# An adaLN transformer block on eight cores: the output bias matmuls behind attention unit 5, three copies issued by ScalarE, 34 warm-up matmuls

## The chip, the cores and the metric

One Trainium2 chip, all 8 cores, one launch. The metric is the time on the device in microseconds of the slowest core, the median over runs.

## What is computed

The input x has 4 batches of 1024 rows of 256. From a condition vector c come six modulation vectors per batch. Cut to what matters:

```
mod = silu(c) @ wmod                       # sa, ca, ga, sb, cb, gb; |ga|, |gb| at least 0.25
h   = layernorm(x) * (1 + ca) + sa
q, k, v = h @ W.T + b                      # 16 heads of 16
a   = softmax(causal(q @ k.T) / 16) @ v
x   = x + ga * (a @ Wo.T + bo)
h   = layernorm(x) * (1 + cb) + sb
w   = top-2 of softmax(h @ Wgate), normalised and summed
x   = x + gb * (h @ Wshared.T + w * (h @ Wexpert.T) + bias)
```

Everything is float32. The softmax's logits are wide, so scores are made from bfloat16 parts that add up to the float32 value.

## The kernel before

**Work per core.** Two cores share a batch: each has the 512 query rows of one parity, and computes keys and values for all 1024 rows. Everything comes in two halves c = 0, 1 (512 keys, 256 own queries each). Heads go in four groups t of four.

**Stages.** (1) Layer norm of the half's rows (`stats`, `norm`; VectorE, with the inverse root on GpSimd, L466). (2) `modc`: modulation columns, 16 matmuls of one column (L966). (3) `h`: eight transposes and the modulation on the way out of PSUM (ScalarE L577 for k = 0 of half 0, VectorE L737 for k = 1). (4) `qk c n`: projections, n = 0, 2 of K (4 matmuls of 512 columns, L1014), n = 1, 3 of Q (4 of 256, L1016); `v`: values (8 of 256, L1028). (5) K and Q are split into three bfloat16 parts: part 0 by ScalarE (`first_part`, L588), the others by VectorE in half 0, by GpSimd and ScalarE in half 1. For half 1 ScalarE copies the projection out twice (L594, L596). (6) `store c n part` (L396): SyncE (SP) copies each part by DMA into the stacked tensors `ks` and `qs`, three copies of part 0, two of part 1, one of part 2. (7) `score c t k` (L1032): a tile of logits on TensorE, whose row maximum VectorE takes (`maximum`, L757); `split` (L764) makes three parts of the maximum in five small steps, `m c t` transposes them, ScalarE copies them into rows of `qs` (L619). These tail rows, and those of `ks`, are filled beforehand: `k_tails` h = 0, 1 by ScalarE (L634), 2, 3 by VectorE (L867); `q_tails` 0 by VectorE (L875), 1 by ScalarE (L642). (8) 48 attention units u: `attend u` (L1066, four matmuls) with its exponentials on ScalarE (L610) and, where masked, a mask on GpSimd (L530); `weigh u` (L1084) times the values. (9) Output projection, second norm, gate and feed-forward.

**Order.** `ORDER` (L107) is one list written out by hand. Each engine walks it and does the steps that are its own, in this order. PSUM banks are given out in turn (`banks`, L218): six before `attend 0`, three beside the attention units, and a tile may be written once the bank's last tile has been taken (`claim`, L960). Which tile follows which in a bank so changes with the order.

**Around the change.** `bvo` (`value_bias`, L990) multiplies the value bias, spread over 128 rows, by Wo: 4 matmuls of 256 columns. It waits on `late_loaded` for all five late loads (`late_loads`, L413: the two bias rows, Wo, the feed-forward weights, Wgate, and the core's own rows into x1), which SP issues at `late`. VectorE adds its result to the bias row (L925), and GpSimd's `scale 0` (L507) waits for that. In the order `bvo` stands behind `qk 1 3` and ahead of `qk 1 2`, `m 0 0` and `attend 0`. `score c t 0` waits until both K and both Q stacks that it reads are complete (six copies each). `fill n` (L1163) issues `FILL[n]` matmuls of 256 columns that nobody reads; `fill 0` stands at the begin, ahead of `modc 0`.

Of the kernel before, what the change touches and what calls it, by code (L numbers as in the profile page):

```python
# [14 lines left out]
ACT = mybir.ActivationFunctionType  # L15
# [64 lines left out]
LAST_UNIT = {g: max(u for u, x in enumerate(UNITS) if NG * x[0] + x[1] == g) for g in range(GROUPS)}  # L80
NP_BUF = 4

FILL = (17, 5, 1, 3, 8, 1, 1, 12)

M_STEPS = 5

QK_ORDER = (("k", 0), ("q", 0), ("k", 1), ("q", 1))


def group(c, t):  # L90
    return NG * c + t


def masked_before(u):
# [10 lines left out]


ORDER = """  # L107
fill 0, silu, heads_rows, k_tails 0, k_tails 1, k_tails 2, stats 0, k_tails 3, norm 0 0, rstd 0 0, store 0 0 0,
    q_tails 0, q_tails 1, modc 0, h 0 0, h 0 1, drop_key, spread, part 0 0 1, part 0 0 2, store 0 0 1, store 0 0 2,
    store 0 1 0, part 0 1 1, store 0 1 1, store 0 1 2, fill 1,  # L110
    fill 2, part 0 1 2, part 0 2 1, stats 1, qk 0 0, rstd 0 1, qk 0 1, qk 0 2, part 0 2 2,
    norm 0 1, store 0 2 0, qk 0 3, store 0 3 0, store 0 2 1, part 0 3 1, store 0 2 2, gbc, v 0 0,
    v 0 1, modc 1, h 1 0, h 1 1, part 0 3 2, store 0 3 1, score 0 0 0, score 0 1 0, score 0 0 1, qk 1 0, v 1 0,
    store 0 3 2, late, store 1 0 0, store 1 0 1, qk 1 1, score 0 0 2, score 0 0 3, score 0 1 1,
    score 0 0 4, store 1 0 2, store 1 1 0, score 0 0 5, score 0 1 2, split 0 0 0, store 1 1 1, part 1 0 1, qk 1 3,
    part 1 0 2, part 1 1 1, bvo, qk 1 2, store 1 1 2, m 0 0, split 0 0 1, store 1 3 0, split 0 0 2, part 1 1 2,
    split 0 0 3, split 0 0 4, part 1 2 1, score 0 1 3, score 0 1 4, score 0 1 5, v 1 1, split 0 1 0,
    split 0 1 1,
attend 0, split 0 1 2, split 0 1 3, split 0 1 4, score 0 2 0, score 0 2 1, store 1 2 0, store 1 2 1,
attend 1, store 1 2 2, score 0 2 2, score 0 2 3,  # L120
attend 2, score 0 2 4, part 1 2 2,
attend 3, score 0 2 5, split 0 2 0, store 1 3 1, split 0 2 1, weigh 0, m 0 1, weigh 1, score 0 3 0, score 0 3 1,
    split 0 2 2, split 0 2 3, part 1 3 1,
attend 4, score 0 3 2, score 0 3 3, score 1 0 0, part 1 3 2, weigh 2, weigh 3,
attend 5,
attend 6, split 0 2 4, score 1 0 1, score 1 0 2, weigh 4, store 1 3 2, score 0 3 4, scale 0, scale 1, weigh 5,
    score 1 0 3, score 0 3 5,
attend 7, score 1 0 4, split 0 3 0, m 0 2, split 0 3 1, score 1 0 5, score 1 0 6, score 1 0 7,
# [110 lines left out]
def adaln_block(nc, x, xo, c_t, wmod, wq_t, wk_t, wv_t, wo_t, wse_t, wgate, bqkv_t, rows, drop_key, out):  # L239
    with ExitStack() as ctx:  # L240
# [153 lines left out]
        @block.sync  # L394
        def _(sp):
            def store(c, n, part):  # L396

                which, mt = QK_ORDER[n]
                heads = slice(mt * HT, (mt + 1) * HT)
                sp.wait_ge(part_ready[c][part], n + 1)  # L400


                for r, x in enumerate(K_PARTS if which == "k" else Q_PARTS):
                    if x == part:
                        rows_to = slice(r, ROWS, len(Q_PARTS))
                        to = ks[rows_to, heads, c * CK:(c + 1) * CK] if which == "k" else qs[rows_to, c, heads, :]
                        sp.dma_start(to, parts[c][n][:, part, :]).then_inc(stacked[c][n], 16)

            def store_out(i):
                taken(sp, ("ffn", i, 1))  # L410
                sp.dma_start(out[i * P:(i + 1) * P, :], res[:, i, :]).then_inc(out_stored, 16)

            def late_loads():  # L413
                sp.dma_start(bob_bc[:, :, :].rearrange("p n d -> p (n d)"), rows.to_broadcast([P, 2 * D])
                               ).then_inc(late_loaded, 16)
                sp.dma_start(wo[:, :, :], wo_t.rearrange("(k p) n -> p k n", p=P)).then_inc(late_loaded, 16)
                sp.dma_start(wse[:, :, :, :], wse_t.rearrange("(k p) (e n) -> p k e n", p=P, e=2)
                               ).then_inc(late_loaded, 16)
                sp.dma_start(wg[:, :, :], wgate.rearrange("(k p) n -> p k n", p=P)).then_inc(late_loaded, 16)
                sp.dma_start(x1[:, :, :], xo.rearrange("(i p) d -> p i d", p=P)).then_inc(late_loaded, 16)  # L420

            def load_x(j):
                sp.dma_start(xs[:, j:j + XN, :], x[j * P:(j + XN) * P, :].rearrange("(j p) d -> p j d", p=P)
                             ).then_inc(x_loaded[j // XN], 16)

            sp.dma_start(ct[:, :], c_t).then_inc(c_loaded, 16)
            wmv = wmod.rearrange("(k p) (m n) -> p k m n", p=P, m=6)
            for n in range(0, CJ, XN):
                load_x(n)
            sp.dma_start(wm[:, :, MOD_SA:MOD_CA + 1, :], wmv[:, :, MOD_SA:MOD_CA + 1, :]).then_inc(wm_loaded[0], 16)  # L430
            sp.dma_start(wk[:, :, :], wk_t.rearrange("(k p) n -> p k n", p=P)).then_inc(wk_loaded, 16)
            sp.dma_start(bqkv[:, :, :], bqkv_t.rearrange("p (w k) -> p w k", w=3)).then_inc(wk_loaded, 16)
            sp.dma_start(wq[:, :, :], wq_t.rearrange("(k p) n -> p k n", p=P)).then_inc(wq_loaded, 16)
            for n in range(CJ, NJ, XN):
                load_x(n)
            sp.dma_start(drop[M_ROW:ALL_ROWS, :], drop_key).then_inc(drop_loaded, 16)
            sp.dma_start(wv[:, :, :], wv_t.rearrange("(k p) n -> p k n", p=P)).then_inc(wv_loaded, 16)
            for m, n in ((MOD_GA, 1), (MOD_SB, 3)):
                sp.dma_start(wm[:, :, m:m + n, :], wmv[:, :, m:m + n, :]).then_inc(wm_loaded[1], 16)
            for what, *arg in PLAN:  # L440
                if what == "store":
                    store(*arg)
                elif what == "late":
                    late_loads()
                elif what == "out":
                    store_out(*arg)
            sp.wait_ge(out_stored, 16 * NI)
# [123 lines left out]
        def _(act):  # L571
# [16 lines left out]
            def first_part(c, n):  # L588
# [3 lines left out]
                wide = CK if which == "k" else CQ  # L592
                bank = bank_of(("qk", c, n))[:, 0:wide]
                act.activation(parts[c][n][:, 0, :], bank, ACT.Identity, bias=bias).then_inc(part_ready[c][0], 1)  # L594
                if c == 1:
                    act.activation(stage[n][:, :], bank, ACT.Identity, bias=bias).then_inc(tile_act, 1)  # L596

# [41 lines left out]
                               .to_broadcast([TAIL, NG, T]), ACT.Identity, bias=of_head[M_ROW:ALL_ROWS, h:h + 1]  # L639
                               ).then_inc(k_tailed_act, 1)  # L640

            def q_tails(c):  # L642
                act.activation(qs[M_ROW:ALL_ROWS, c, :, :],
                               blank[M_ROW:ALL_ROWS, 0:CQ].rearrange("p (o n) -> p o n", o=1)
                               .to_broadcast([TAIL, H, CQ]), ACT.Identity, bias=of_head[M_ROW:ALL_ROWS, HG:HG + 1]
                               ).then_inc(q_tailed[c], 1)

            act.wait_ge(c_loaded, 16)
            act.activation(ect[:, :], ct[:, :], ACT.Exp, scale=-1.0).then_inc(silu_step, 1)
            for what, *arg in PLAN:  # L650
                if what == "k_tails" and arg[0] < 2:
                    k_tails(*arg)
                elif what == "q_tails" and arg[0] == 1:
                    q_tails(*arg)
                elif what == "h" and taker((what, *arg)) == "act":
                    modulate(*arg)
                elif what == "h2" and taker((what, *arg)) == "act":
# [31 lines left out]
        def _(dve):  # L689
# [66 lines left out]

            def maximum(c, t, k):  # L757
                i, piece, h0, heads, key0, keys = MAX_TILES[c][k]
                tile_wait(dve, ("score", c, t, k))
                dve.tensor_reduce(mpart[:, t % 2, h0:h0 + heads, i - CI * c, piece],  # L760
                                  bank_of(("score", c, t, k))[:, 0:heads * keys].rearrange("p (h n) -> p h n", h=heads),
# [128 lines left out]
            for what, *arg in PLAN:  # L890
# [3 lines left out]
                    drop_slot()  # L894
                elif what == "k_tails" and arg[0] >= 2:
                    k_tails(*arg)
                elif what == "q_tails" and arg[0] == 0:
                    q_tails(*arg)
                elif what == "stats":
                    first_norm(*arg)  # L900
# [357 lines left out]
```

## Time and profile before

| | us |
|---|---|
| median of 2 runs | 146.43 (146.15 to 146.71) |
| the profiled execution, its own time | 145.14 |
| span of its slowest core (core 5) | 143.4 |
| spans of all cores | 139.3 to 143.4 |
| TensorE busy (share of the span) | 123.9 (86%) |
| VectorE | 93.3 (65%) |
| ScalarE | 79.1 (55%) |
| GpSimd | 49.2 (34%) |

The profile shows one execution. The span runs from a core's first to its last instruction; the device time is a little longer. Busy shares are averages over stages with different limits, so the stretches in the rows below say more.

### The profile page before, as it was taken

What the parts mean: (1) busy time and instruction counts of PE and PEld (TensorE: products, weight loads), DVE (VectorE), ACT (ScalarE), POOL (GpSimd) and SP (SyncE); (2) the same over time, 40 slices, a digit from 0 to 9 for tenths busy, and PEclk for the clock granted to TensorE, in tenths of its full rate; (3) what the DMA queues carried; (4) which work ended last, traced back from release to release, by engine and by line L of the source; (5) the groups of instructions that cost most, each with busy time, mean ns of one, the idle gap of its engine ahead of it and who ended that gap; (6) DMA issues with size and microseconds to landing.
All of it is one profiled execution on the core that took longest, in us unless ns stands there. A gap on an engine that the chain in (4) does not pass through costs nothing.

```text
span 143.4 us, 2768 instructions; the slowest of 8 cores (139.3 to 143.4 us)
## 1 busy us (share of the span) xinstructions
PE 123.9 (86%) x1008; PEld 79.1 (55%) x1008; DVE 93.3 (65%) x251; ACT 79.1 (55%) x113; POOL 49.2 (34%) x85
## 2 busy tenths in 40 slices
PE   2749999989910199999988999999999999999795
PEld 2449568946600155654434564454566568568594
DVE  3676489751550025899999997988679551534683
ACT  4999253233530007965646866876856897952120
POOL 6070001995540003268993310400223961040400
PEclk9975799968995559999999999999999999999999
DMA  3999236265289931622000000000000000110002
GB/s 91 174 268 332 87 103 155 59 162 154 83 183 270 186 80 34 170 75 55 2 2 5 0 5 0 0 0 5 0 0 7 0 0 5 35 39 5 0 0 73
DMA packets 12022, 10.40 MB, mean 73 GB/s; under 512 B 1642, under 2 KB 11114, under 8 KB 12010
## 3 DMA queue, kind: packets, MB, share of 16 engines
q1 hardware_dynamic: 12010, 10.24, 27.7%
q8 instruction: 8, 0.13, 0.4%
q14 instruction: 4, 0.03, 0.1%
HBM read 4.99 MB, written 0.52 MB: 38 GB/s over the span
## 4 chain that ended last, share of the span: by engine, by line
PE 72%; DVE 13%; issue 7%; DMA 5%; SPq 1%; POOL 1%; POOLq 0%
PE ps_o L1097 12%; DVE mpart L760 11%; PE ps_t L1080 10%; PE ps_x L1047 10%; PE ps_t L1014 6%; DMA wm<-wmod 5%; PE ps_x L1159 4%; PE ps_x L1053 3%; PE ps_x L1028 2%; PE ps_t L1028 2%; PE ps_x L975 2%; PE ps_t L1167 2%; PE ps_x L1003 2%; PE ps_x L996 1%; PE ps_x L1122 1%
## 5 line engine op out<-in xcount | busy, mean ns | idle before, releaser
L760 DVE TENSOR_REDUCE mpart<-ps_x 128x1 f32<-128x512 f32 (+1 forms) x75 | 48.1, 684 | 11.9 <-PE ps_x L1053 9.3
L616 ACT ACTIVATE probs<-ps_t 128x1024 f32<-128x1024 f32 (+3 forms) x48 | 37.7, 810 | 13.6 <-PE ps_t L1080 12.9
L1047 PE MATMUL ps_x<-ks,qs 109*128 109x512 bf16 (+1 forms) x89 | 26.9, 353 | 1.6 <-DVE mpart L760 0.9
L533 POOL TENSOR_SCALAR_AFFINE_SELECT probs<-probs 128x256 f32<-128x256 f32 x32 | 13.3, 418 | 38.3 <-ACT probs L616 38.1
L1097 PE MATMUL ps_o<-probs,v 128*17 128x256 f32 (+3 forms) x384 | 23.0, 330 | 0.2 <-POOL probs L533 0.2
L1080 PE MATMUL ps_t<-qs,ks 109*128 109x256 bf16 (+3 forms) x192 | 22.8, 246 | 0.0
L1080 PEld LDWEIGHTS ps_t<-qs,ks 109*128 109x128 bf16 x192 | 15.4, 98 | 8.1 <-issue 2.2
L594 ACT ACTIVATE parts<-ps_t,bqkv 128x512 bf16<-128x512 f32 (+1 forms) x5 | 3.2, 644 | 21.8 <-PE ps_t L1014 21.5
L1047 PEld LDWEIGHTS ps_x<-ks,qs 109*128 109x128 bf16 x89 | 7.9, 98 | 12.0 <-issue 4.9
L1053 PE MATMUL ps_x<-mask_b,ident_b 128*128 128x256 bf16 (+1 forms) x43 | 13.8, 320 | 0.0
L1097 PEld LDWEIGHTS ps_o<-probs,v 128*17 128x17 f32 x384 | 7.9, 96 | 9.5 <-issue 6.5
L470 POOL TENSOR_SCALAR ln_ve<-ln_mv_ 128x1 f32<-128x1 f32 (+1 forms) x6 | 1.7, 285 | 27.3 <-DVE ln_mv_ L705 27.3
L1167 PE MATMUL ps_t<-mask_b,ident_b 128*128 128x256 bf16 x48 | 8.1, 338 | 2.6 <-POOL mask_b L461 2.6
L996 PE MATMUL ps_x<-wo,bv_b 128*128 128x256 f32 x4 | 2.0, 667 | 9.6 <-issue 9.6
L1014 PE MATMUL ps_t<-ht,wk 128*128 128x512 f32 x16 | 9.5, 726 | 0.0
L622 ACT ACTIVATE qs<-ps_x 12x1024 bf16<-12x1024 bf16 x7 | 7.1, 1016 | 3.8 <-PE ps_x L1062 3.7
L484 POOL TENSOR_TENSOR rest<-stage,parts 128x512 f32<-128x512 f32 (+1 forms) x4 | 3.7, 914 | 15.4 <-ACT stage L596 15.4
L1167 PEld LDWEIGHTS ps_t<-mask_b,ident_b 128*128 128x128 bf16 x48 | 5.7, 121 | 4.4 <-POOL mask_b L461 2.6
L637 ACT ACTIVATE ks<-blank,of_head 13x4096 bf16<-13x4096 bf16 x2 | 7.3, 3694 | 0.8 <-POOL of_head L543 0.8
L925 DVE TENSOR_TENSOR bob_bc<-bob_bc,ps_x 128x256 f32<-128x256 f32 x1 | 0.4, 421 | 10.6 <-PE ps_x L996 10.6
L996 PEld LDWEIGHTS ps_x<-wo,bv_b 128*128 128x128 f32 x4 | 1.2, 324 | 10.2 <-issue 10.0
L475 POOL TENSOR_TENSOR ln_rs<-ln_ve,nhalf 128x2 f32<-128x2 f32 (+1 forms) x8 | 6.2, 780 | 0.5
(164 smaller groups left out, 200.0 us busy)
## 6 DMA issues: line engine op xcount, KB each, us to landing
ks<-parts SPq DMA_DIRECT2D x24, 128.0 KB, 2.4
qs<-parts SPq DMA_DIRECT2D x24, 64.0 KB, 2.0
xs<-x SPq DMA_DIRECT2D x4, 256.0 KB, 6.8
wm<-wmod SPq DMA_DIRECT2D x1, 768.0 KB, 8.4
wm<-wmod SPq DMA_DIRECT2D x1, 512.0 KB, 6.7
wse<-wse_t SPq DMA_DIRECT2D x1, 512.0 KB, 7.4
x<-xo SPq DMA_DIRECT2D x1, 512.0 KB, 11.7
out<-res SPq DMA_DIRECT2D x4, 128.0 KB, 1.8
```

The source lines that it names most:

```text
L475: pool.tensor_tensor(rstd[s][:, some], ve[s][:, some], nhalf[:, 0:min(n, XN)], ALU.pow).then_inc(ln_rstd[s][c], 1)
L533: pool.affine_select(out=pr, in_=pr, compare_op=ALU.is_ge, fill=0.0, base=1, pattern=[[0, HG], [2, OT]], channel_multiplier=-1).then_inc(m ...
L616: act.activation(probs[u % NP_BUF][:, :, 0:width], ps_t[u % 2][:, :, 0:width], ACT.Exp, scale=SCORE_SCALE).then_inc(exp_done, 1)
L622: act.activation(qs[M_ROW:M_ROW + MROWS, c, HG * t:HG * (t + 1), :], bank_of(("m", c, t)).bitcast(BF16)[M_ROW:M_ROW + MROWS, 0:CQ] .rearra ...
L637: act.activation(ks[M_ROW:ALL_ROWS, h:H:HG, :], blank[M_ROW:ALL_ROWS, :].rearrange("p (o n) -> p o n", o=1) .to_broadcast([TAIL, NG, T]), ...
L760: dve.tensor_reduce(mpart[:, t % 2, h0:h0 + heads, i - CI * c, piece], bank_of(("score", c, t, k))[:, 0:heads * keys].rearrange("p (h n) - ...
L1014: mm = pe.matmul(bank, wk[:, k, mt * P:(mt + 1) * P], keys, start=(k == 0), stop=(k == KT - 1))
L1047: mm = pe.matmul(bank[:, h * keys:(h + 1) * keys], qs[:, c, HG * t + h0 + h, q0:q0 + P], ks[:, HG * t + h0 + h, key0:key0 + keys], start=( ...
L1053: mm = pe.matmul(to, ident_b[:, :], mask_b[:, :].rearrange("p (o n) -> p o n", o=1) .to_broadcast([P, heads, 2 * P]), start=False, stop=True)
L1080: mm = pe.matmul(ps_t[u % 2][:, h, 0:width], ks[:, HG * t + h, j * P:(j + 1) * P], qs[:, c, HG * t + h, first:CQ], start=True, stop=True)
L1097: mm = pe.matmul(ps_o[32 * h:32 * h + DH + 1, first:CQ], v[:, j, HG * t + h, :], probs[u % NP_BUF][:, h, 0:width], start=(j == 0), stop=(u ...
L1167: pe.matmul(spare[:, 0:2 * P], ident_b[:, :], mask_b[:, :], start=True, stop=True)
```

## The change

`FILL[0]` becomes 34. `bvo` moves from between `qk 1 3` and `qk 1 2` to behind `attend 5`, and `qk 1 2` and `qk 1 3` change places. `k_tails 3` moves from ahead of `norm 0 0` to behind `modc 0`. `q_tails 1` moves from the head of the order to behind the splits that follow `attend 0`, and from ScalarE to VectorE. The three copies of part 0 of the first Q tile of half 0 (`store 0 1 0`) are issued by ScalarE, right after it has made that part, and no longer by SP. The first maximum of a group waits until VectorE's first two split steps of the group two before are done.

```diff
-FILL = (17, 5, 1, 3, 8, 1, 1, 12)
+FILL = (34, 5, 1, 3, 8, 1, 1, 12)
+FROM_ACT = ((0, 1, 0),)
...
-fill 0, silu, heads_rows, k_tails 0, k_tails 1, k_tails 2, stats 0, k_tails 3, norm 0 0, rstd 0 0, store 0 0 0,
-    q_tails 0, q_tails 1, modc 0, h 0 0, h 0 1, drop_key, spread, part 0 0 1, part 0 0 2, store 0 0 1, store 0 0 2,
+fill 0, silu, heads_rows, k_tails 0, k_tails 1, k_tails 2, stats 0, norm 0 0, rstd 0 0, store 0 0 0,
+    q_tails 0, modc 0, k_tails 3, h 0 0, h 0 1, drop_key, spread, part 0 0 1, part 0 0 2, store 0 0 1, store 0 0 2,
...
-    score 0 0 4, store 1 0 2, store 1 1 0, score 0 0 5, score 0 1 2, split 0 0 0, store 1 1 1, part 1 0 1, qk 1 3,
-    part 1 0 2, part 1 1 1, bvo, qk 1 2, store 1 1 2, m 0 0, split 0 0 1, store 1 3 0, split 0 0 2, part 1 1 2,
+    score 0 0 4, store 1 0 2, store 1 1 0, score 0 0 5, score 0 1 2, split 0 0 0, store 1 1 1, part 1 0 1, qk 1 2,
+    part 1 0 2, part 1 1 1, qk 1 3, store 1 1 2, m 0 0, split 0 0 1, store 1 3 0, split 0 0 2, part 1 1 2,
...
-attend 0, split 0 1 2, split 0 1 3, split 0 1 4, score 0 2 0, score 0 2 1, store 1 2 0, store 1 2 1,
+attend 0, split 0 1 2, split 0 1 3, split 0 1 4, q_tails 1, score 0 2 0, score 0 2 1, store 1 2 0, store 1 2 1,
...
-attend 5,
+attend 5, bvo,
...
         @block.sync
         def _(sp):
             def store(c, n, part):
+                if (c, n, part) in FROM_ACT:
+                    return
...
                 act.activation(parts[c][n][:, 0, :], bank, ACT.Identity, bias=bias).then_inc(part_ready[c][0], 1)
+                if (c, n, 0) in FROM_ACT:
+                    act.wait_ge(part_ready[c][0], n + 1)
+                    for r, x in enumerate(Q_PARTS):
+                        if x == 0:
+                            act.dma_start(qs[r:ROWS:len(Q_PARTS), c, mt * HT:(mt + 1) * HT, :], parts[c][n][:, 0, :]
+                                          ).then_inc(stacked[c][n], 16)
...
             def maximum(c, t, k):
                 i, piece, h0, heads, key0, keys = MAX_TILES[c][k]
+                if k == 0 and group(c, t) >= 2:
+
+                    dve.wait_ge(m_step[t % 2], M_STEPS * (group(c, t) // 2 - 1) + 2)
```

ScalarE's `q_tails` function goes, and VectorE's is called for both halves.

## Rows read from the trace of the kernel before

**Rows 1.** Chain of waits, core 5: start us, us, what.

```profile
28.98 0.69 issue
...
41.21 8.58 issue
...
55.82 1.73 PE ps_x L1028 x8
```

**Rows 2.** Chain of waits, core 4, 36 to 50 us.

```profile
40.60 5.25 issue
```

**Rows 3.** DMA issues of the page: count, KB each, median us to landing.

```profile
x<-xo SPq DMA_DIRECT2D x1, 512.0 KB, 11.7
```

**Rows 4.** Timeline, core 5, 38 to 58: start us, us, engine, line, operation.

```profile
38.01 1.91 SPq L420 DMA_DIRECT2D x<-xo  x1
...
39.08 1.06 PE L1016 MATMUL ps_x<-ht,wq 128*128 128x256 f32 x4
...
49.79 2.05 PE L996 MATMUL ps_x<-wo,bv_b 128*128 128x256 f32 x4 [9.64 <-issue]
...
51.88 0.42 DVE L925 TENSOR_TENSOR bob_bc<-bob_bc,ps_x 128x256 f32<-128x256 f32 x1 [10.60 <-PE ps_x L996]
...
52.74 0.20 DVE L786 TENSOR_TENSOR m<-mrest,m 128x8 bf16<-128x8 f32 x1
...
54.45 0.28 PE L1062 MATMUL ps_t<-ident_b,m 128*12 128x128 bf16 x2
...
57.39 0.60 PE L1080 MATMUL ps_t<-qs,ks 109*128 109x256 bf16 x4
```

**Rows 5.** Engines by stretch, core 5: columns as in the first line.

```profile
core 5: us, PE busy (x) PEld busy (x) DVE busy (x) ACT busy (x) POOL busy (x), PEclk, DMA share, GB/s
9.10:12.40 3.30, 3.30 (x17) 3.30 (x18) 2.58 (x6) 3.30 (x2) 1.48 (x2) 0.53 0.96 302
39.20:49.80 10.60, 0.96 (x6) 0.49 (x4) 2.08 (x5) 1.14 (x3) 1.88 (x3) 0.70 0.99 214
54.50:57.20 2.70, 2.70 (x17) 2.02 (x17) 1.97 (x4) 2.39 (x4) 1.16 (x1) 1.00 0.13 32
62.50:76.30 13.80, 12.48 (x124) 5.87 (x122) 13.77 (x30) 7.65 (x13) 11.70 (x17) 1.00 0.09 25
76.30:105.00 28.70, 28.70 (x319) 15.06 (x319) 24.54 (x57) 21.15 (x31) 4.65 (x12) 1.00 0.01 2
```

**Rows 6.** Timeline of VectorE from 54 us and of TensorE from 63.6, core 5.

```profile
58.46 3.68 DVE L760 TENSOR_REDUCE mpart<-ps_x 128x2 f32<-128x512 f32 x6 [0.54 <-PE ps_x L1053]
...
63.92 0.38 PE L1047 MATMUL ps_x<-ks,qs 109*128 109x512 bf16 x1
```

**Rows 7.** Timeline, core 5, the first 27 us.

```profile
2.61 3.60 PE L1167 MATMUL ps_t<-mask_b,ident_b 128*128 128x256 bf16 x17 [2.61 <-POOL mask_b L461]
...
7.84 1.36 DVE L870 TENSOR_SCALAR ks<-blank,of_head 13x4096 bf16<-13x4096 bf16 x1
...
8.20 2.38 POOL L475 TENSOR_TENSOR ln_rs<-ln_ve,nhalf 128x2 f32<-128x2 f32 x2
...
9.08 3.35 PE L975 MATMUL ps_x<-silu,wm 128*128 128x1 f32 x16 [2.86 <-DMA wm<-wmod]
...
10.69 3.69 ACT L643 ACTIVATE qs<-blank,of_head 13x4096 bf16<-13x4096 bf16 x1
11.38 1.29 DVE L876 TENSOR_SCALAR qs<-blank,of_head 13x4096 bf16<-13x4096 bf16 x1
...
14.28 0.81 DVE L737 TENSOR_SCALAR ht<-ps_x,modc 128x512 f32<-128x512 f32 x1 [1.35 <-PE ps_x L1003]
...
25.14 1.51 POOL L475 TENSOR_TENSOR ln_rs<-ln_ve,nhalf 128x2 f32<-128x2 f32 x2
```

**Rows 8.** SP's issues, then the DMA issues of 48.2 to 49.5 with their landing.

```profile
23.54 2.75 SPq L407 DMA_DIRECT2D qs<-parts  x1
...
48.23 0.60 SPq L407 DMA_DIRECT2D qs<-parts  x1
...
qs<-parts SPq DMA_DIRECT2D x1, 64.0 KB, 5.6
```

More of the change, by code:

```diff
@@ L640, in k_tails @@
                                ).then_inc(k_tailed_act, 1)
[L642 to L646, printed above, removed]
             act.wait_ge(c_loaded, 16)
@@ L652, in _ @@
                     k_tails(*arg)
-                elif what == "q_tails" and arg[0] == 1:
-                    q_tails(*arg)
                 elif what == "h" and taker((what, *arg)) == "act":
@@ L896, in _ @@
                     k_tails(*arg)
-                elif what == "q_tails" and arg[0] == 0:
+                elif what == "q_tails":
                     q_tails(*arg)
```

## The prediction, made blind

> **What bounds the kernel now.** I read the cores first (page heading), then the chain of waits, then the order of time around the longest wait, then engines by stretch. The spans lie within 3%, core 5 is the slowest, so the sum is made on it: 143.4 us of span, 145.14 us for the profiled execution. In its chain [rows 1] the reader is to see one piece that is no work: 8.58 us of "issue" from 41.21 to 49.79, in front of the output bias matmuls (bvo). Core 4 has the same piece with 5.25 us, beginning at 40.60 [rows 2], so it is no accident of one core. It is a transfer: the last late load (own rows into x1) takes 11.7 us to land [rows 3] from its issue at 38.01 [rows 4], so it lands at 49.7, and the first bvo matmul starts at 49.79 [rows 4]. bvo waits on all five late loads though it reads one. Behind it in TensorE's order stand the last K projection, the row maxima of group 0 and every attention unit. Over 39.2 to 49.8 TensorE is busy 0.96 us, VectorE 2.08, ScalarE 1.14, while the DMA engines are busy 0.99 of the time [rows 5]. After it nothing of that kind comes: in 62.5 to 76.3 VectorE is busy 13.77 of 13.8 us (it bounds), in 76.3 to 105 TensorE 28.70 of 28.7 [rows 5].
>
> **The change, part by part.**
>
> *The wait goes.* Before, attention unit 0 starts at 57.39 [rows 4]. After, the last Q projection's place at 39.08 [rows 4] is taken by the K projection; a V tile streams as many columns (8 matmuls of 256 against 4 of 512) and takes 1.73 [rows 1], so it ends at 40.8, and the Q projection (1.06 by its row) at some 41.8. VectorE's maxima end at 41.21 [rows 1]; the splits that remain take four small operations, from the end of the bias addition at 52.30 to 52.94 [rows 4], 0.64 and with a hand-over some 0.8, so 42.0. The transposed maxima follow at 42.05. From them to unit 0 it was 54.45 to 57.39, 2.94 us [rows 4], with TensorE busy all the time (2.70 of 2.70) [rows 5]; the same work stands there, so unit 0 starts at 45.0. What is late next: ScalarE now has the copies of both projections between 40.8 and unit 0; by the stretches, 1.14 us (the Q pair and a second part) and 2.39 us (the K pair and the maxima rows) [rows 5], 3.5 in all, ending at 44.3, just inside. The banks are free: each tile there follows one taken before 41.3. Gain 57.39 - 45.0 = 12.4 us. Bounds: if ScalarE also waits out one of GpSimd's subtractions (1.16 us in 54.5 to 57.2 [rows 5]), 11.4; if nothing but TensorE counts (41.8 + 2.94 = 44.7), 12.7.
>
> *bvo behind unit 5.* At half clock it took 2.05 us [rows 4] (the stretch has clock 0.70 and below [rows 5]), so about 1.0 at full. VectorE's addition is 0.42 [rows 4]. It falls where VectorE is busy all the time, and it takes a turn of the three banks beside the attention. Between 0.42 (only VectorE counts) and 1.3 (both in a row, less a bit); I take 0.9, as the next maxima stand behind it in both orders. Its own wait: it stands about one us behind the first score of half 1, which was at 63.92 [rows 6], so near 52 after; the late loads land at 49.7 or sooner. It waits for nothing, with 2 us to spare. GpSimd's scaling stands behind its masks of the same units and gets the bias in time.
>
> *Filling the Q tail rows of half 1 moves from ScalarE to VectorE*, behind the first splits: 1.29 us as half 0's do [rows 7]. VectorE had 0.54 us of idle there [rows 6], the rest is paid because it bounds from there on: +0.7 (0 to 1.3). The added wait in the maximum is on VectorE's own earlier step, done one group before; 0.
>
> *The head.* ScalarE's Q tails took 3.69 us, 10.69 to 14.38 [rows 7], and all that stood behind them was the first modulation, which so can begin about one us earlier. VectorE did its modulation at 14.28 [rows 7]. After: normalised rows, Q tails (1.29, at 11.38), the modulation's small copies, then the moved K tails (1.36) [rows 7], and only then the modulation: 14.3 again, if nothing comes sooner. So the K tails lose their cover (they ran at 7.84 while VectorE waited for GpSimd) and are paid on VectorE. What that gives back: GpSimd's two powers took 2.38 beside them and 1.51 later without [rows 7]; 0.85 us sooner. And the first half (k = 0) of the first K projection, about 0.9, can run before VectorE's half is there. The modulation columns on TensorE began at 9.08 and took 3.35 us, at granted clock 0.53 [rows 5, 7], after TensorE had idled from 6.21 to 9.08. 17 fills took 3.60, 0.212 each [rows 7]; 34 at that price take 7.2 and end at 9.82, 0.7 late; if the clock rises on the way they end about 8 to 9.4 and the columns take half, 1.7. Head in all: 0.85 + 0.9 less some half clock, 1.5 earlier; bounds 0.7 later (fills in the way, clock unchanged) and 3 earlier (columns halved and everything behind it follows).
>
> The Trainium skill (SBUF — State Buffer, SBUF: two separate sides) says VectorE and GpSimd lock one pair of ports from each other for a whole instruction; by it the 0.85 us would come back in full, by the rows alone it is only one pair against another. Both are inside the bounds above.
>
> *Three copies from ScalarE.* One costs the queue 0.60 [rows 8], so 1.8 on ScalarE between its second and third first part; it delays the third by some 0.6, covered because VectorE is still at part two. SP, whose issues of this stage end at 48.83, gets 1.8 ahead. One of the copies moved took 2.75 on SP [rows 8]; if that price goes along, ScalarE pays 4. The scores at 29.67 waited 0.69 for such copies [rows 1]; they land sooner with the head, so the head's gain passes.
>
> *Keys and queries of half 1.* The first score of half 1 started at 63.92 [rows 6] and needs twelve copies, the last issued at 48.23 and landed 5.6 later, at 53.8 [rows 8]: ten us spare before. After, it stands at 63.92 - 12.4 + 0.7 - 1.5 = 50.7, and the copy lands at 53.8 - 1.8 - 1.5 = 50.5. The cover is just gone. I add 0.3 (0 to 3).
>
> Sum: 143.4 - 12.4 + 0.9 + 0.7 - 1.5 + 0.3 = 131.4 of span, that is -12.0; with the 1.74 us around the span 133.1 for a profiled execution. The median of the runs shown is 146.43, 1.3 above the profiled one, so the median after is **134.4 us**.
>
> **Rivals.**
>
> *The copies become the wait.* SP runs ahead, but the DMA engines were 0.99 busy when these copies were under way [rows 5], so nothing lands sooner than with the head's shift held against it: landing stays at 53.8, and the first score of half 1 waits 3.1 us. 134.4 - 0.3 + 3.1 = 137.2. Against: late loads also start earlier, and VectorE has up to three tiles to work off. The Trainium skill (DMA: Bandwidth & Descriptors, Issuing engines are not separate DMA queues) says that issuing from a second engine saves only the issuing time, as the same 16 engines do the transfers. This rule speaks for this rival; the 0.99 agrees with it.
>
> *ScalarE stalls on a copy.* 2.75 in place of 0.6: the third and fourth first parts come 2 us late, VectorE's parts, norm and the transposes behind them too. The head's 1.5 is lost and 0.5 more: 136.4. For: on SP one copy did stall. Against: its price is one copy's, and others beside it went at 0.6.
>
> *Better than forecast.* Fills raise the clock on every core before the columns: head 3 earlier, copies in time: 134.4 - 1.5 - 0.6 = 132.3.
>
> *The change doesn't do what it says.* The late loads land later than bvo's new place, so the wait moves behind unit 5. They would have to slip from 49.7 past 52; a slip of 5 us gives about 138.
>
> *Slower than before.* TensorE's clock falls in the attention part. Place: 76.3 to 105, where TensorE is busy throughout. Work of 28.7 us at full clock costs as much again at half (matmuls that count 2.4 GHz run at 1.2); from 12 us of it at half the gain is gone, and with half the stretch (14.35) it ends at 148.8. Against: granted clock 1.00 over both stretches [rows 5], and the change takes the one long idle time away. The only falls in the trace are at idle times or light work.
>
> **Chances.** Forecast 0.60, better 0.12, copies 0.14, ScalarE stall 0.08, wait moved 0.04, slower 0.02. Faster by over 2% (2.9 us, about what a measurement of this kernel can tell from no change) holds in all but the last and a part of the last but one: 0.97; within 2% 0.02; slower 0.01. The range: low is full head gain and no costs, 146.4 - 12.4 - 3 = 131.0; high reaches past the copies rival, 138.0; both ends of the small costs lie in it.
>
> **What would show it.** Right: no idle of TensorE over 1 us between 37 and 50, unit 0 near 43.5 (45.0 less the head), bvo of about 1 us at clock 1.00 near 50 to 52, first K projection at about 14 in place of 15.3. Wrong: a new "issue" piece at the first score of half 1 (copies), ScalarE copies over 1 us each, columns still taking 3.3 us after the fills, or VectorE idle in the stretch that it bounds, which would say that Q tails and bvo cost less than I charged. A gap in front of unit 0 would say that ScalarE, not TensorE, is the end of that sum.

## The result, and the profile after

The kernel after takes 133.86 us, the median of 11 runs (132.44 to 134.91), and its ratio to the kernel before is 0.913 (95% interval 0.907 to 0.920), so 8.7% faster. The forecast, 134.4 against 146.43, was a ratio of 0.918. (Some runs of the kernel before took about 157 us with disturbed cores; the ratio leaves them out, and its undisturbed runs took 144.9 to 146.9.) The total agrees with the forecast, but two of its terms do not: they were wrong in opposite directions, and on the slowest core they nearly cancelled.

The cores of the profiled execution after (133.24 us), two of the eight:

```profile
core 4: 131.2 us, clock 0.987
core 5: 128.9 us, clock 1.000
```

Core 5, the slowest before, is 14.5 us shorter, and all cores but core 4 end between 127.9 and 128.9. The timeline of core 4 (start us, us, engine, line, operation) answers to [rows 4], [rows 6] and [rows 7]; line numbers have moved by two to five:

```profile
2.62 5.48 PE L1172 MATMUL ps_t<-mask_b,ident_b 128*128 128x256 bf16 x34 [2.62 <-POOL mask_b L465]
...
7.76 1.53 POOL L479 TENSOR_TENSOR ln_rs<-ln_ve,nhalf 128x2 f32<-128x2 f32 x2
...
8.89 1.92 PE L980 MATMUL ps_x<-silu,wm 128*128 128x1 f32 x16 [0.79 <-DMA wm<-wmod]
...
11.68 1.29 DVE L875 TENSOR_SCALAR ks<-blank,of_head 13x4096 bf16<-13x4096 bf16 x1
...
12.65 2.33 PE L1019 MATMUL ps_t<-ht,wk 128*128 128x512 f32 x4 [0.26 <-ACT ht L581]
13.00 0.81 DVE L739 TENSOR_SCALAR ht<-ps_x,modc 128x512 f32<-128x512 f32 x1
...
16.43 1.92 ACTq L603 DMA_DIRECT2D qs<-parts  x3
...
39.82 0.60 PE L1085 MATMUL ps_t<-qs,ks 109*128 109x256 bf16 x4
...
40.39 1.29 DVE L881 TENSOR_SCALAR qs<-blank,of_head 13x4096 bf16<-13x4096 bf16 x1
...
49.40 0.38 PE L1052 MATMUL ps_x<-ks,qs 109*128 109x512 bf16 x1 [2.18 <-DMA qs<-parts]
...
50.69 1.97 PE L1001 MATMUL ps_x<-wo,bv_b 128*128 128x256 f32 x4
...
52.70 0.42 DVE L930 TENSOR_TENSOR bob_bc<-bob_bc,ps_x 128x256 f32<-128x256 f32 x1 [2.12 <-PE ps_x L1001]
```

The reader is to see, in order: the 34 fills end at 8.10, ahead of the weights' landing, and the modulation columns behind them take 1.92 us in place of 3.35; the two powers on GpSimd take 1.53 in place of 2.38; ScalarE issues its three copies in 1.92 us; unit 0 starts at 39.82 (39.8 to 40.9 over the cores, where it was 53.3 to 57.4). Ahead of 49.40 there is a new wait: TensorE stands still for 2.18 us in front of the first score of half 1, for a copy into `qs`. Core 4 is the only core of this execution that waits there for a copy. bvo, right behind, takes 1.97, about what it took before, and VectorE idles 2.12 us for it, in the stretch that it bounds; on the other seven cores bvo takes 1.06. The granted clock has fallen there: engines by stretch, core 4 (columns as in the first line):

```profile
core 4: us, PE busy (x) PEld busy (x) DVE busy (x) ACT busy (x) POOL busy (x), PEclk, DMA share, GB/s
9.10:12.40 3.30, 3.29 (x30) 2.95 (x29) 3.13 (x7) 2.37 (x2) 0.20 (x1) 1.00 0.97 292
48.00:53.00 5.00, 3.60 (x30) 2.73 (x31) 1.43 (x3) 1.20 (x2) 1.47 (x3) 0.73 0.66 175
```

In the first of these stretches the clock is at its full level (2.4 GHz), where it was 0.53 before [rows 5]. The chain of waits of core 5 (start us, us, what) stands against [rows 1]:

```profile
14.50 1.12 PE ps_t L1019 x2
...
19.15 1.73 PE ps_x L991 x8
...
27.09 0.22 PE ps_x L1052 x2
...
28.41 1.72 PE ps_t L1019 x4
...
31.85 0.90 PE ps_x L1021 x4
...
33.12 3.68 DVE mpart L765 x6
...
37.66 0.27 PE ps_t L1067 x2
```

The 8.58 us piece is gone: from VectorE's six maxima (ending at 36.80) to the transposed maxima at 37.66 it is 0.86 us, against 41.21 to 54.45 before. The 0.69 us ahead of the first scores is gone too, and the first pair of scores takes 0.22 where it took 0.52 (the chain before, below in the part on the prediction).

### The profile page after: what moved, and what is told of

Read it like the earlier page. It is cut to its first block, busy times and chain, and to the rows that moved or that the text cites. A ratio compares the mean times of both kernels' runs of the same rounds, so it can differ in the third digit from the quotient of the medians.

```text
span 131.2 us, 2808 instructions; the slowest of 8 cores (127.9 to 131.2 us)
## 1 busy us (share of the span) xinstructions
PE 121.2 (92%) x1025; PEld 76.9 (59%) x1025; DVE 94.3 (72%) x252; ACT 75.5 (58%) x112; POOL 48.5 (37%) x85
## 4 chain that ended last, share of the span: by engine, by line
PE 69%; DVE 11%; DMA 8%; SPq 4%; POOL 2%; issue 2%; ACT 1%; POOLq 0%; DVEq 0%
PE ps_o L1102 14%; PE ps_t L1085 11%; PE ps_x L1052 11%; DVE mpart L765 5%; DMA qs<-parts 5%; PE ps_x L1164 4%; SPq L411 4%; PE ps_t L1019 3%; DMA xs<-x 3%; PE ps_x L1058 3%; PE ps_t L1033 3%; POOL ln_rs L479 2%; PE ps_x L1127 1%; PE ps_t L1164 1%; PE ps_x L1021 1%
## 5 line engine op out<-in xcount | busy, mean ns | idle before, releaser
L537 POOL TENSOR_SCALAR_AFFINE_SELECT probs<-probs 128x256 f32<-128x256 f32 x32 | 13.4, 419 | 43.7 <-ACT probs L626 43.5
L1058 PE MATMUL ps_x<-mask_b,ident_b 128*128 128x256 bf16 (+1 forms) x42 | 13.0, 309 | 0.0
L1172 PE MATMUL ps_t<-mask_b,ident_b 128*128 128x256 bf16 x65 | 9.4, 307 | 2.6 <-POOL mask_b L465 2.6
L1172 PEld LDWEIGHTS ps_t<-mask_b,ident_b 128*128 128x128 bf16 x65 | 7.1, 111 | 4.3 <-POOL mask_b L465 2.6
L598 ACT ACTIVATE parts<-ps_t,bqkv 128x512 bf16<-128x512 f32 (+1 forms) x4 | 2.5, 634 | 6.8 <-PE ps_t L1019 6.6
L1164 PE MATMUL ps_x<-wse_g,ht 128*128 128x256 f32 x24 | 6.4, 387 | 0.0
L1019 PE MATMUL ps_t<-ht,wk 128*128 128x512 f32 x12 | 6.0, 606 | 0.4 <-ACT ht L581 0.3
L479 POOL TENSOR_TENSOR ln_rs<-ln_ve,nhalf 128x2 f32<-128x2 f32 (+1 forms) x8 | 5.3, 677 | 0.5
L642 ACT ACTIVATE ot<-ps_o 128x256 f32<-128x256 f32 x8 | 3.1, 384 | 4.0 <-PE ps_o L1102 4.0
L713 DVE TENSOR_SCALAR xn<-xs,ln_mv_,ln_rs 128x256 f32<-128x256 f32 x8 | 3.1, 425 | 2.2 <-POOL ln_rs L479 2.1
L493 POOL TENSOR_TENSOR parts<-rest,parts 128x512 bf16<-128x512 f32 (+1 forms) x4 | 3.7, 914 | 2.6 <-ACT parts L610 2.6
```

Source lines behind the costliest of these rows:

```text
L479: pool.tensor_tensor(rstd[s][:, some], ve[s][:, some], nhalf[:, 0:min(n, XN)], ALU.pow).then_inc(ln_rstd[s][c], 1)
L537: pool.affine_select(out=pr, in_=pr, compare_op=ALU.is_ge, fill=0.0, base=1, pattern=[[0, HG], [2, OT]], channel_multiplier=-1).then_inc(m ...
L1019: mm = pe.matmul(bank, wk[:, k, mt * P:(mt + 1) * P], keys, start=(k == 0), stop=(k == KT - 1))
L1058: mm = pe.matmul(to, ident_b[:, :], mask_b[:, :].rearrange("p (o n) -> p o n", o=1) .to_broadcast([P, heads, 2 * P]), start=False, stop=True)
L1164: mm = pe.matmul(bank[:, 0:D], ht2[:, k, i * P:(i + 1) * P], wse_g[:, k, e, :], start=(k == 0), stop=(k == KT - 1))
L1172: pe.matmul(spare[:, 0:2 * P], ident_b[:, :], mask_b[:, :], start=True, stop=True)
```

## The experiments

Three groups ran, each on one chip with the kernel before beside it: its median there was 146.0, 146.6 and 146.0 us. The kernel after ran beside the last group only, so in the first two groups a run stands against it by the ratios to the kernel before. The theory at the start: the old wait was worth 12.4 us, the head a few more, and part of it went to the copies of half 1, which became the next wait. The rival: nothing takes its place, only bvo's own cost is paid.

**bvo moved alone.** The kernel before with

```diff
-    part 1 0 1, qk 1 3, part 1 0 2, part 1 1 1, bvo, qk 1 2, ...
+    part 1 0 1, qk 1 2, part 1 0 2, part 1 1 1, qk 1 3, ...
-attend 5,
+attend 5, bvo,
```

and the added wait of the maximum, which no run tests by itself.

> The kernel before with bvo behind unit 5 and the two projections in their new order, nothing else. Theory A (the wait is worth 12.4 us, the copies of half 1 are its heir): unit 0 starts 12 us earlier than before on the slowest core, the first score of half 1 then waits 2 to 3 us for copies that land where they landed (53.8), and the run is 136 to 138 us. Rival B (the copies do not matter, only bvo's own 0.9 us is paid): 134 to 135 us and no wait over 0.7 us at that score.

139.55 us (138.47 to 141.94), ratio 0.955 (0.942 to 0.968). Unit 0 starts at 43.4 to 44.7 on all cores, 12.7 to 14.0 us sooner than core 5 had it; the other cores had it at 53.3 to 56.2 and gain less. The profiled execution (141.25 us) is one of the longer ones. In it the first score of half 1 waits on every core, 0.8 to 2.7 us on cores 0 to 3 and 4.0 to 6.1 on cores 4 to 7; on core 7:

```profile
56.65 0.58 PE L1050 MATMUL ps_x<-ks,qs 109*128 109x512 bf16 x1 [5.99 <-DMA qs<-parts]
```

Rival B falls. Theory A was right in kind and too mild for this execution: on six cores over 2.4 us are lost, and on five of them TensorE then works at a lower clock (this score takes 0.58, not 0.38, and the granted clock is 0.50 over 56.6 to 60.6 us).

**All but bvo.** The kernel after with bvo and the two projections at their old places.

```diff
-    part 1 0 1, qk 1 2, part 1 0 2, part 1 1 1, qk 1 3, ...
+    part 1 0 1, qk 1 3, part 1 0 2, part 1 1 1, bvo, qk 1 2, ...
-attend 5, bvo,
+attend 5,
```

> The kernel after with bvo at its old place and the old order of the two projections; all of the head stays. Theory A: the head is worth 3 to 4.5 us of its own, because the loads are issued earlier by as much; TensorE still idles about 8 us ahead of bvo, and the run is 141 to 143 us. Rival B (the head is worth something only if nothing waits behind it): the late loads land at about the old time, the idle grows by what the head gave, and the run stays at 145 to 146 us.

142.28 us (142.07 to 142.63), ratio 0.977 (0.970 to 0.984). So the rest of the change is worth 3.7 us by itself (2.3%), as theory A had it. The wait is back at 5.1 to 8.9 us over the cores; on core 2:

```profile
44.66 2.05 PE L1001 MATMUL ps_x<-wo,bv_b 128*128 128x256 f32 x4 [8.89 <-issue]
```

4.5% for bvo and 2.3% for the rest make 6.8%, and together they give 8.7%. The difference, 1.9% or about 2.7 us, is little more than the intervals allow. A reason for it would be that the head's copies from ScalarE relieve just the queue that the moved bvo exposes; the run with all copies from SP, below, speaks for that, but no run shows this share by itself.

**17 fills.**

```diff
-FILL = (34, 5, 1, 3, 8, 1, 1, 12)
+FILL = (17, 5, 1, 3, 8, 1, 1, 12)
```

> The kernel after with 17 fills. Theory A (the fills raise the clock for the modulation columns and what follows): the columns take 3.3 us instead of 1.92, the first K projection starts 0.5 to 1 us later and partly at half clock, and the run is 1 to 2 us longer, 135 to 136. Rival B (VectorE's K tails bound the first projection, whatever TensorE's clock): within 0.5 us of the kernel after.

Four executions took 133.81, 136.09, 136.12 and 136.78 us. The shortest is as short as the kernel after (133.86), so what the seventeen fills are worth in the total is not shown: anything from nothing to 2 or 3 us. What they do in the head is in the trace. Core 7, where it is most:

```profile
2.61 3.44 PE L1172 MATMUL ps_t<-mask_b,ident_b 128*128 128x256 bf16 x17 [2.61 <-POOL mask_b L465]
...
10.13 3.54 PE L980 MATMUL ps_x<-silu,wm 128*128 128x1 f32 x16 [4.07 <-DMA wm<-wmod]
...
15.52 0.81 DVE L739 TENSOR_SCALAR ht<-ps_x,modc 128x512 f32<-128x512 f32 x1 [0.27 <-PE ps_x L1008]
...
16.55 1.06 PE L1019 MATMUL ps_t<-ht,wk 128*128 128x512 f32 x1
```

TensorE idles 4.07 us, the columns take 3.54 at half clock (granted 0.50), and the first K projection begins at 16.55, its first matmul taking 1.06. It is not so on every core: on core 4, behind 2.25 us of idle, the columns took 1.92 at granted clock 1.00, as with 34 fills. Unit 0 starts at 40.4 to 44.7 over the cores, where with 34 fills it is 39.8 to 41.1. The seventeen extra matmuls cost next to nothing: in the first profile of the kernel after the columns behind them still wait 0.16 to 1.25 us for the weights on seven cores, and only on core 1 not at all.

**All copies from SP.**

```diff
-FROM_ACT = ((0, 1, 0),)
+FROM_ACT = ()
```

> The kernel after with all copies issued by SP. Theory A (SP's issue time is the limit of the first scores and of the copies of half 1): the first scores wait 1 to 2 us for their copies, TensorE falls to half clock there on some cores, and the run is 2 to 3 us longer, about 136.5. Rival B (the 16 DMA engines are the limit, only issue time is saved): within 0.5 us of the kernel after, with the same wait at the first score of half 1.

136.70 us (134.66 to 136.97), ratio 0.929 (0.916 to 0.943): 2.8 us above the kernel after by the medians, 2.4 by the ratios, whose intervals overlap a little. Unit 0 is not later (40.3 to 41.3), so the part of theory A about the first scores was right on one core only (0.56 us on core 1). The price comes at the first score of half 1, which waits 2.5 to 5.7 us on every core, on core 3:

```profile
53.42 0.58 PE L1052 MATMUL ps_x<-ks,qs 109*128 109x512 bf16 x1 [5.72 <-DMA qs<-parts]
```

Rival B, the same wait as before, falls: in the kernel after the longest was 2.2 us in one profile and 2.8 in the other. SP begins its nine Q copies in a row at 41.5 to 43.6 over the cores, and at 38.2 to 40.8 in the kernel after: 3.2 us later on average, more than the 1.8 us of issuing that SP has to do again. The Trainium skill (DMA: Bandwidth & Descriptors, Issuing engines are not separate DMA queues) says that a second issuing engine saves the issuing time alone, "usually small" beside the DMA. Here that time was not small for the run, about 2.4 us, because SP's queue is on the path.

**bvo at its old place, waiting for Wo alone.** The kernel before with

```diff
-                pe.wait_ge(late_loaded, 16 * LATE)
+                pe.wait_ge(wo_loaded, 16)
                 pe.wait_ge(bv_spread, 1)
```

the load of Wo on its own semaphore, and VectorE's addition waiting for the other four.

> The kernel before, bvo at its old place, but waiting for the load of wo alone (its own semaphore), VectorE's addition for the rest. Theory A (the old wait was for the last of five loads, own rows into x1, not for what bvo reads): bvo starts when wo has landed, about 43 in place of 46 to 50, but VectorE's addition still waits for the bias row and x1 at its place ahead of the splits, so the maxima of group 0 stay late: unit 0 gains 2 to 4 us at most, and the run is 143 to 145 us. Rival B (wo lands as late as the rest): bvo starts within 1 us of before, no change.

144.97 us (144.25 to 145.63), ratio 0.990 (0.983 to 0.997), beside 146.6. bvo starts at 41.0 to 44.7, and on core 1 its addition then waits:

```profile
44.71 2.04 PE L999 MATMUL ps_x<-wo,bv_b 128*128 128x256 f32 x4 [5.97 <-issue]
...
49.97 0.42 DVE L928 TENSOR_TENSOR bob_bc<-bob_bc,ps_x 128x256 f32<-128x256 f32 x1 [10.10 <-DMA x<-xo]
...
52.03 0.37 PE L1065 MATMUL ps_t<-ident_b,m 128*12 128x128 bf16 x2 [2.73 <-DVE m L788]
```

The load of x1 is the releaser by name. bvo's place held two engines at once: TensorE, and VectorE with the splits behind the addition. A better wait at the wrong place gave 1.0%, a better place 4.5% by itself.

**The tails back in the head.** The kernel after with `k_tails 3` ahead of `norm 0 0`, and `q_tails 1` on ScalarE at its old place.

```diff
-stats 0, norm 0 0, ... q_tails 0, modc 0, k_tails 3, h 0 0, ... split 0 1 4, q_tails 1, score 0 2 0
+stats 0, k_tails 3, norm 0 0, ... q_tails 0, q_tails 1, modc 0, h 0 0, ... split 0 1 4, score 0 2 0
```

> The kernel after with the Q tails of half 1 back on ScalarE at the head and the last K tails back ahead of the norm. Theory A (ScalarE's 3.7 us hold its modulation, and VectorE's K tails hold GpSimd's powers): the powers take 2.4 us in place of 1.53, the first K projection starts at 15.3 in place of about 13, unit 0 comes 2 us later, and VectorE is 0.7 to 1.3 us less busy behind it; together 0.5 to 1.5 us longer, 134.5 to 135.5. Rival B (the head hides it and VectorE's 1.29 us behind unit 0 is what counts): 0.5 to 1.3 us shorter than the kernel after.

136.82 us (136.62 to 137.31), ratio 0.933 (0.926 to 0.940), 3 more than the kernel after, twice the most that theory A allowed. Core 5:

```profile
7.69 1.36 DVE L883 TENSOR_SCALAR ks<-blank,of_head 13x4096 bf16<-13x4096 bf16 x1
...
8.05 2.38 POOL L479 TENSOR_TENSOR ln_rs<-ln_ve,nhalf 128x2 f32<-128x2 f32 x2
...
10.71 3.69 ACT L653 ACTIVATE qs<-blank,of_head 13x4096 bf16<-13x4096 bf16 x1
...
12.88 0.81 DVE L747 TENSOR_SCALAR ht<-ps_x,modc 128x512 f32<-128x512 f32 x1
...
14.43 0.78 ACT L581 ACTIVATE ht<-ps_x,modc 128x512 f32<-128x512 f32 x1
```

With the columns fast, VectorE's modulation is at 12.88, and ScalarE's, behind its Q tails, at 14.43: now ScalarE holds the first K projection, at 15.3 on all eight cores. Unit 0 starts at 42.2 to 43.9, 2 to 3 us later, and on core 5 the copies wait 2.79 us on top. Behind unit 0 a core without that wait is 0.7 us shorter (core 1: 129.2 - 42.3 = 86.9, against 87.6 in the kernel after), which is what the Q tails on VectorE cost beside bvo, forecast at 0.7. GpSimd's powers take 2.38 again while VectorE fills K tails. The Trainium skill (SBUF — State Buffer, SBUF: two separate sides) has a VectorE operation in a two-port mode and one of GpSimd block each other for a whole instruction; the trace agrees, 2.38 against 1.53, though it does not show the mode.

**Late loads behind the copies of half 1.** The kernel after with

```diff
-    store 0 3 2, late, store 1 0 0, ... qk 1 3, store 1 1 2, m 0 0
+    store 0 3 2, store 1 0 0, ... qk 1 3, store 1 1 2, late, m 0 0
```

> The kernel after with the five late loads issued by SP behind the copies of half 1's first two projections, bvo still behind unit 5. Theory A (the copies are late because 1.5 MB of late loads go ahead of them through the same 16 engines): the last copy for the first score of half 1 lands before 43 on every core, that score waits for nothing, but now bvo waits for x1, issued near 42 and landing near 51 to 52, for 2 to 3 us; 133 to 135 us. Rival B (SP's issue rate alone makes them late): they land 2 to 3 us earlier only, the time of five issues.

137.99 us (137.22 to 139.56), ratio 0.942 (0.931 to 0.953). The copies wait is gone on every core. The six copies issued from 36.15 to 39.98 land in 2.0 us (core 0), so by about 42. In the kernel after the copies of this stretch had medians of 4.5 to 4.7 us, and the one that the score waited for took 6.5 (core 4). The DMA issues of 36 to 40.5 us in this run, and of 42.8 to 43.4 us in the kernel after:

```profile
qs<-parts SPq DMA_DIRECT2D x6, 64.0 KB, 2.0
```

```profile
qs<-parts SPq DMA_DIRECT2D x1, 64.0 KB, 6.5
```

In the kernel after they share the 16 DMA engines with 1.5 MB of late loads: theory A. But bvo now waits on every core, 1.6 to 5.0 us, on core 0:

```profile
53.75 2.04 PE L1001 MATMUL ps_x<-wo,bv_b 128*128 128x256 f32 x4 [4.74 <-issue]
```

The run is 4 us longer than the kernel after, above what I expected. This is the prediction's rival of the wait that moves behind unit 5; here it takes later loads to bring it about.

**The same, with bvo behind unit 8.** In addition

```diff
-attend 5, bvo,
+attend 5,
-attend 6, ... score 0 3 4, scale 0, scale 1, weigh 5,
+attend 6, ... score 0 3 4, weigh 5,
...
-attend 8, weigh 6,
-attend 9, scale 2, ...
+attend 8, bvo, weigh 6,
+attend 9, scale 0, scale 1, scale 2, ...
```

> As the run with the late loads behind the copies, with bvo behind unit 8 and GpSimd's first two scalings behind unit 9. Theory A: neither the copies nor bvo wait, all cores have a tail of 87.5 us behind unit 0, no core falls to half clock, and the slowest core ends at 128 to 129.5 us, the run at 130.5 to 131.5. Rival B (VectorE bounds that stretch anyway, and the wait only was in front of it): within 1 us of the kernel after, 133 to 134.

136.92 us (135.98 to 138.04), ratio 0.933 (0.925 to 0.940): both theories missed. Neither copies nor bvo wait on any core, yet the tail behind unit 0 is 90.7 to 93.4 us. What is new is on GpSimd, core 3:

```profile
57.78 0.42 POOL L537 TENSOR_SCALAR_AFFINE_SELECT probs<-probs 128x256 f32<-128x256 f32 x1 [1.03 <-DVE mpart L765]
58.16 1.27 POOL L515 TENSOR_TENSOR gbias<-bob_bc,gate_bc 128x512 f32<-128x512 f32 x1
59.39 1.41 POOL L517 TENSOR_TENSOR wo_g<-wo,gate_bc 128x256 f32<-128x256 f32 x2
60.76 2.49 POOL L520 TENSOR_TENSOR wse_g<-wse,gate_bc 128x512 f32<-128x512 f32 x2
63.20 2.48 POOL L526 TENSOR_TENSOR x<-x,gbias 128x512 f32<-128x512 f32 x2
65.64 1.15 POOL L537 TENSOR_SCALAR_AFFINE_SELECT probs<-probs 128x256 f32<-128x256 f32 x3
```

I had put all scalings in one piece: 7.5 us without a mask, while TensorE's weighing waits for one (3.04 us at 66.20 in the same trace).

**The same, with the scalings where no mask follows.** Late loads and bvo as in the last run, and

```diff
-    ... weigh 4, store 1 3 2, score 0 3 4, scale 0, scale 1, weigh 5, ... attend 9, scale 2,
+    ... weigh 4, store 1 3 2, score 0 3 4, weigh 5, ... attend 9,
-attend 15, score 1 1 7, ...
-attend 23, score 1 2 5, ...
+attend 15, scale 0, scale 1, score 1 1 7, ...
+attend 23, scale 2, score 1 2 5, ...
```

> Late loads behind the copies of half 1, bvo behind unit 8, and GpSimd's scalings behind units 15 and 23, where no mask follows at once. Theory A (in the run with bvo behind unit 8 the 7.4 us of scalings in one piece held the masks and so the weighing, nothing else was wrong): tail behind unit 0 of 86 to 88 us on all cores, no wait over 1 us, 130.5 to 132 us. Rival B (bvo behind unit 8 itself costs the 4 us, or the loads that are under way then slow something): 135 us or more again.

**130.27 us** (129.97 to 130.97), ratio 0.896 (0.889 to 0.903), the fastest version of the study: 3 us under the kernel after on the same chip. All eight cores, the first and last of them here, lie within 0.5 us (127.4 to 127.9):

```profile
core 0: 127.7 us, clock 1.000
...
core 7: 127.4 us, clock 1.000
```

The tail behind unit 0 is 87.1 to 87.4 us on each. With the masks no longer behind the scalings the 3 to 6 us of the run before are gone, so they were the cause. Rival B, that bvo behind unit 8 costs something by itself, falls.

**The kernel after once more, and two single changes beside it.** The kernel after, unchanged:

> The kernel after, unchanged, beside the three that follow, so that they stand against it on one chip: 133 to 135 us, unit 0 at 40 to 41.5 on every core, and on one or two cores a wait of over 1 us at the first score of half 1.

133.32 us (132.16 to 135.84), ratio 0.913 (0.903 to 0.924). Seven cores of eight wait at the first score of half 1, 0.5 to 2.8 us, more of them than I expected; unit 0 is at 40.2 to 41.1.

Three more copies from ScalarE:

```diff
-FROM_ACT = ((0, 1, 0),)
+FROM_ACT = ((0, 1, 0), (1, 1, 0))
```

> The kernel after with ScalarE issuing the three part 0 copies of the first Q projection of half 1 as well. Theory A (the copies of half 1 stand behind the late loads in the DMA engines, whoever issues them): these three are issued sooner, but the last ones only 1.8 us sooner at most, and ScalarE pays 1.8 us or more ahead of the copies that unit 0 needs; within 1 us of the kernel after, either sign. Rival B (SP's issuing is what makes them late): no wait at the first score of half 1 on any core, 132 to 133 us.

135.73 us (134.74 to 136.36), ratio 0.934 (0.925 to 0.943): 2.4 more than the kernel after, worse than either theory. No core waits at that score any more, but ScalarE issues its copies while the late loads are under way. Chain of waits and ScalarE's timeline, core 2:

```profile
32.97 0.55 ACTq L603
33.55 2.95 ACTq L603
36.53 0.96 ACTq L603
```

```profile
37.54 0.47 ACT L606 ACTIVATE stage<-ps_x,bqkv 128x256 f32<-128x256 f32 x1 [4.60 <-issue]
```

One copy takes 2.95 us to issue, about as one did on SP before [rows 8]. The projection's bank is released late, TensorE waits 3.89 us for it, and unit 0 moves to 45.7. On core 7 one copy takes 2.22; on the other six the three take 2.0 to 3.0 us together, and unit 0 is at 41.5 to 44.1. The three copies land 8.3 us after their issue (median, core 2), so the late loads hold them as they hold SP's. That is the mechanism of the prediction's ScalarE rival. It did not happen to the three copies in the head of this change, at 1.9 to 2.4 us together, when no late load had been issued yet.

The scalings alone moved in the kernel after:

> The kernel after with GpSimd's scalings alone moved, behind units 15 and 23. Theory A (in the kernel after VectorE is the bound there, the scalings lie beside it): within 0.5 us of the kernel after. Rival B (the masks behind the scalings are late in the kernel after too): 1 to 2 us shorter, and VectorE idles less between 50 and 64.

```diff
-    ... scale 0, scale 1, ... attend 9, scale 2,
+attend 15, scale 0, scale 1, ... attend 23, scale 2,
```

132.63 us (131.49 to 133.74), ratio 0.909 (0.898 to 0.919), against 0.913 (0.903 to 0.924): 0.7 less, inside the intervals. The tail of a core without a wait is 87.0 us (core 3: 127.3 - 40.3), against 87.5 to 87.6 in the first profile of the kernel after. Some half microsecond may be hidden there; the runs don't settle it. By subtraction the rest of the best version's 3 us, about 2.5, is the wait for the copies and what the lower clock costs behind it.

## Why the prediction came out as it did

The chain of waits of core 5 before (start us, us, what), to set beside the chain after:

```profile
21.19 1.73 PE ps_x L986 x8
...
29.67 0.52 PE ps_x L1047 x2
...
36.26 0.90 PE ps_x L1016 x4
```

- **The wait: as forecast in place, cause and size.** On core 5 the first Q projection of half 1 starts 21.1 us before unit 0 in the kernel before (36.26 to 57.39) and 8.7 after (31.85 to 40.59). The difference is the forecast 12.4. From the transposed maxima to unit 0 it is 2.93 us (37.66 to 40.59), forecast at 2.94. The releaser was the x1 load, shown by the run that waits for Wo alone. By the same two points the other cores gained 9.1 to 12.4 us.
- **The head: the step "Head in all ... 1.5 earlier" was mis-sized, and its bound of 3 too narrow.** It measured 4.4 us on core 5 (the same projection at 31.85 in place of 36.26), and 1.6 to 4.6 over the cores. I had summed only what changes up to the first K projection. That is worth 2.0 (the gate matmuls start at 19.15 in place of 21.19). The rest came later: the 0.69 us ahead of the first scores [rows 1] went, and with it the low clock behind it, which that core had paid for in six scores, their masks and a projection. Of the parts, the moved tails are worth 3 us by their run. The 17 extra fills brought unit 0 forward by up to 4 us on single cores, but their run does not settle what they are worth in the total. The parts overlap: without the moved tails ScalarE holds the first projection at 15.3 us on all cores, however fast the columns are.
- **The copies of half 1: the step that adds 0.3 was mis-sized, and its mechanism was the rival's.** The forecast had the copy land at 50.5, 0.2 us ahead of its score at 50.7. Measured waits: 2.2 us on core 4 in the first profile, 0.5 to 2.8 on seven cores in the second. Two things were missing. On core 4 the score was ready at 47.2, 3.5 us sooner than summed, because of the head, and the copy landed at 49.4, only 1.1 sooner. And behind its wait core 4 worked at a lower clock (granted 0.64 over 49.4 to 52.7 us), so bvo took 1.97 us and not 1.06. On core 4 the way from unit 0 to the end is 131.2 - 39.8 = 91.4 us, on cores 0, 1 and 3, without the wait, 87.5 to 87.6.
- **bvo and the Q tails: as forecast together.** Forecast 0.9 + 0.7 = 1.6 us. Before, unit 0 to the end is 143.4 - 57.4 = 86.0 us; after, on the three cores just named, 87.5 to 87.6. At full clock bvo's chain piece is 0.89 us (core 3). Alone, bvo adds 0.9 (the tails back in the head, core 1: 86.9) and the Q tails add 1.0 (bvo at its old place: 87.0 on five cores), so each hides a little of the other.
- **The fills: right in kind.** They ended at 8.1 to 9.0 over the cores, and the columns took 1.84 to 1.92 us in place of 2.4 to 3.5.
- **The added wait of the maximum** was put at 0. No run tests it apart from the rest; the 1.5 us behind unit 0 leave it little room.
- **The sum** met the median because two misses nearly cancel on the slowest core, core 4: its unit 0 starts at 39.8 where 43.5 was forecast (-3.7), and the way behind it is 91.4 - 86.0 = 5.4 us longer than core 5's before, where 1.9 were forecast (+3.5). So the forecast of 131.4 us of span came out against 131.2 measured by luck: two wrong terms met. On the other seven cores it was 2.5 to 3.5 us too high; on core 5, the one it was made on, unit 0 came 2.9 us sooner than summed and the way behind it was 0.4 longer, 128.9 in all.
- **Of the rivals**, the copies did become the wait, at 2.2 us and not 3.1 in the first profile; ScalarE's stall and the moved wait appeared only in other versions; the granted clock was 1.00 over 64 to 105 us on all cores. The price of "better than forecast" was added up wrongly: it takes 0.6 off for the copies where the sum had put on 0.3, so it should read 132.6.
- **A sign was misread:** VectorE idle in the stretch that it bounds was to mean that bvo and the Q tails cost less than charged. On core 4 VectorE did idle, 2.12 us, but for a bvo at the lower clock, and the way behind unit 0 was longer.

## What to carry to other kernels

When a wait of ten microseconds is taken out, everything that was hidden below it gets a due time. List the next transfers in the order of their use and compare each landing with its new due time, with every gain that the same change makes upstream already subtracted. Order loads by due time, not by readiness: here the loads that nobody needed soon stood ahead of copies that everybody did, and moving them, with their only early reader and the scalings behind it, gave a further 2%. And on an in-order engine a group of long side jobs needs a place where none of its short urgent jobs is due.

## What the runs showed of the hardware that I had not expected

- The issue of a DMA can itself hold its engine: about 0.6 us for most copies, but 2.95 on ScalarE and 2.75 on SP [rows 8] for one copy. In the kernel after, SP's issue of the x1 load took 0.54 to 2.89 us over the cores. For SP this costs nothing until its queue is on the path; for ScalarE it held up the release of a bank at once.
- A copy of 64 KB landed 2.0 us after its issue when the late loads came behind it, 4.5 to 6.5 us with them under way, and 8.3 us when ScalarE issued it among them.
- Behind a wait of 2.2 us the granted clock fell on core 4 (0.64 over 49.4 to 52.7 us, bvo 1.97 us), while behind one of 2.8 us on core 2 of the repeated run it stayed at 1.00 (50.8 to 53.5 us):

```profile
50.85 0.38 PE L1052 MATMUL ps_x<-ks,qs 109*128 109x512 bf16 x1 [2.79 <-DMA qs<-parts]
...
51.95 1.05 PE L1001 MATMUL ps_x<-wo,bv_b 128*128 128x256 f32 x4
```

So the price of a wait on TensorE differs from core to core by about a microsecond, and with it the slowest core.
